# Cross attention: an Exp of its own for each full head, with a negated maximum as bias and a sum

**Trace summary.** How to read it: one execution, slowest core, us unless ns; L and a number is a source line. 1 busy time by engine, 2 the same in 40 slices (tenths; PEclk the granted TensorE clock), 3 DMA queues, 4 the chain that set the end, 5 groups by cost and what they waited for, 6 DMA issues and landing times.

```text
span 289.6 us, 5917 instructions; the slowest of 8 cores (287.4 to 289.6 us)
## 1 busy us (share of the span) xinstructions
PE 274.5 (95%) x1967; PEld 223.8 (77%) x1967; DVE 233.9 (81%) x922; ACT 194.1 (67%) x652; POOL 92.0 (32%) x132
## 2 busy tenths in 40 slices
PE   8999789899999999999999999999999999889994
PEld 4655445668989899999999999899889987556541
DVE  6875979897788898787778779987555599999986
ACT  2488899489888986845437000673699886767753
POOL 1544232565121201521717200412014323012534
PEclk9999799999999999999999999999999999999999
DMA  6996000000000000000000000000000000000011
GB/s 144 253 313 223 1 2 0 1 1 3 0 2 1 2 1 0 2 1 2 0 2 2 1 2 0 0 3 0 2 1 0 3 0 2 1 2 0 1 36 36
DMA packets 4229, 7.61 MB, mean 26 GB/s; under 512 B 479, under 2 KB 2971, under 8 KB 4072
## 3 DMA queue, kind: packets, MB, share of 16 engines
q1 hardware_dynamic: 3480, 6.02, 7.3%
q10 hardware_dynamic: 720, 1.23, 1.6%
HBM read 6.72 MB, written 0.52 MB: 25 GB/s over the span
## 4 chain that ended last, share of the span: by engine, by line
PE 65%; DVE 15%; ACT 8%; DMA 6%; SPq 4%; issue 2%; POOL 0%; DVEq 0%; ACTq 0%
PE PM L649 10%; PE PM L610 5%; PE PM L612 5%; PE PM L611 5%; DMA fb<-in_L_ffn_expert_b_dram 5%; PE PM L583 5%; PE PM L707 5%; PE PM L687 4%; PE PM L580 3%; PE PM L857 3%; PE PM L699 2%; SPq L406 2%; DVE xc L1701 2%; PE PM L516 2%; ACT b_p L926 2%; DVE b_p L1656 2%
## 5 line engine op out<-in xcount | busy, mean ns | idle before, releaser
L649 PE MATMUL PM<-wdn,m_h 128*128 128x128 f32 x256 | 31.7, 275 | 0.0
L649 PEld LDWEIGHTS PM<-wdn,m_h 128*128 128x128 f32 x256 | 30.2, 192 | 0.0
L1036 ACT ACTIVATE m_h<-PM 128x512 f32<-128x512 f32 x32 | 18.3, 597 | 15.3 <-PE PM L612 15.0
L1058 ACT ACTIVATE b_p<-PM,b_nm 128x128 f32<-128x128 f32 x64 | 22.8, 380 | 3.5 <-DVE b_nm L1565 3.4
L1253 POOL TENSOR_TENSOR m_h<-m_h 128x512 f32<-128x512 f32 x16 | 18.4, 1166 | 13.7 <-ACT m_h L1036 13.7
L583 PEld LDWEIGHTS PM<-m_h 77*128 77x128 f32 x144 | 20.3, 191 | 1.4
L583 PE MATMUL PM<-m_h 77*128 77x128 f32 x144 | 20.6, 274 | 0.0
L1538 DVE SCALAR_TENSOR_TENSOR xc<-PM,m_w,xc 128x128 f32<-128x128 f32 x56 | 18.3, 344 | 2.6 <-PE PM L649 2.0
L926 ACT ACTIVATE b_p<-PM,a_nm 128x128 f32<-128x128 f32 x64 | 18.2, 399 | 2.5 <-DVE a_nm L1405 2.4
L610 PE MATMUL PM<-b_xh,wup_h 128*128 128x256 f32 x64 | 19.6, 306 | 0.0
L1240 POOL TENSOR_TENSOR s_rs<-s_ve,mhalf 128x2 f32<-128x2 f32 x12 | 8.6, 714 | 33.6 <-DVE s_ve L1459 33.5
(11 more groups left out here) (308 smaller groups left out, 878.7 us busy)
## 6 DMA issues: line engine op xcount, KB each, us to landing
staging<-in_L_ffn_w_up_dram SPq DMA_DIRECT2D x2, 512.0 KB
wdn<-in_L_ffn_w_down_dram SPq DMA_DIRECT2D x1, 1024.0 KB
m_h<-in_x_dram SPq DMA_DIRECT2D x4, 128.0 KB, 4.8
staging<-in_L_attn_Wq_dram SPq DMA_DIRECT2D x1, 512.0 KB
wo<-in_L_attn_Wo_dram SPq DMA_DIRECT2D x1, 512.0 KB
fw<-in_L_ffn_expert_w_dram SPq DMA_DIRECT2D x1, 512.0 KB
b_p<-in_fused_dram ACTq DMA_DIRECT2D x1, 448.0 KB, 5.5
late<-in_late_dram SPq DMA_DIRECT2D x1, 408.0 KB
```

The costliest lines, as they stand in the source:

```text
L649: last = mm(ch.PB[:, f, (e % 4) * 128:(e % 4) * 128 + 128], ch.m_h[:, 2 * e + k, b * T:b * T + T], wdn[:, 2 * e + k, :], start=(k == 0), s ...
L1036: f(ch.m_hj[:, j, :], ch.PB[:, j % 2, :], ACT.Relu).then_inc(B["relu_r"].sem, 1)
L1058: last = f(ch.b_p[:, j, :], ch.PB[:, h, i * T:i * T + T], ACT.Exp, bias=ch.b_nm[:, j:j + 1], accum_out=ch.b_sum[:, j:j + 1])
```

**Timings so far.**

| | before |
|---|---|
| time, median of 3 runs (lowest to highest) | 292.17 us (291.7 to 294.0) |
| the profiled execution: its time, its span | 291.39 us, 289.6 us |
| spans of the 8 cores | 287.4 to 289.6 us |
| granted TensorE clock, mean by core | 0.993 to 1.000 |
| busy over the span: TensorE / VectorE / ScalarE / GpSimd | 95% / 81% / 67% / 32% |
| chain that ended last: TensorE / VectorE / ScalarE / DMA | 65% / 15% / 8% / 6% |

**Reference program.**

```python
NUM_HEADS = 16
STRIDE_LIST = [1, 2, 4, 8, 1, 2, 4, 8, 1, 2, 4, 8, 1, 2, 4, 8]
scale = 1.0 / HEAD_DIM ** 0.5                 # HEAD_DIM is 8
for h in range(NUM_HEADS):
    s = STRIDE_LIST[h]
    K_h, V_h = K[:, h, ::s, :], V[:, h, ::s, :]
    scores = jnp.einsum('btd,bsd->bts', Q[:, h], K_h) * scale
    attn = jax.nn.softmax(scores, axis=-1)
    head_outs.append(jnp.einsum('bts,bsd->btd', attn, V_h))
out = jnp.stack(head_outs, axis=2).reshape(B, T, D_MODEL) @ Wo.T + bo
...
gate_logits = jax.nn.softmax(x @ gate_w + gate_b, axis=-1)    # 8 experts
weights = gate_logits * (gate_logits >= 0.1)
```

**Patch.** In cross attention the four heads with 77 keys get a ScalarE Exp each, which reads the scores from PSUM, takes the negated maximum of the head as bias and returns the sum through `accum_out`. VectorE's subtraction and sum are left out for that class, and the one Exp over 584 columns becomes six: four of 77 columns, one over the heads with 39 keys (156 columns) and one over the rest (120 columns). The scale of the scores moves to the queries: their eviction gets `scale` and a bias that is scaled beforehand (`bqs` has a second column). In the gate's softmax, the subtraction and the sum on VectorE are left out in the same way, and its one Exp becomes one for each of the two samples. The lists `ORDER` for all four engines are new, from their beginnings on; they hold the same number of steps for each chain as before, but VectorE's two fewer for each.

```diff
--- before.py
+++ after.py
@@ -107,30 +107,30 @@
 ORDER = {
     "pe": (
-        "aaabbabaaccwbabbaacddacbaccbadcbaadbaabdcdbcdbaacbacbbdcdcadabbdcbdcadcaadabbddccacbbbaaddbdaccabaab"
+        "aabbabcabcaabbwacaacbaddaccabbdcabadbadbadccbbcaabcdbacddcdaadbcbdcbcadadabbdacdccabbbaddabdaccabaac"
...
     "act": (
-        "awabbaaacbacdabbacdabaacabcwbdcdbbacbcbdwwdcdabaccdwcaddadbbdacabadbbccbbabacaddcacbdcaccddbdddaacac"
+        "awbabcaaabcabadbacbadababaccwbcbbdcbaddwcdcdaaccbdcdawddwbdbacaababdbccbbaacddaccbacdcabcddbcadadaca"
...
     "dve": (
-        "aawabbwbacwcbwcwaddawcbdaabwdbwbcacawawcadbcdaabbaddaacbawacacaabbbbbcabwddadwabdbbcbcacbccwcbddbdcd"
+        "awaabcbbcacwwbwcwababwadabddbdcwacwaacacdbwwbbdbaaaadadcawcbcababababcadbddawdabbcbcbcccbacwbdwddbcd"
...
@@ -209,7 +209,7 @@
         mhalf = sb("mhalf", [128, GB])
         warm = sb("warm", [128, 1])
         rzb = sb("rzb", [128, 3])
-        bqs, bks = sb("bqs", [128, 1]), sb("bks", [128, 1])
+        bqs, bks = sb("bqs", [128, 2]), sb("bks", [128, 1])
         wvc = sb("wvc", [128, 64])
         woe = sb("woe", [128, 128])
         bvc = sb("bvc", [128, 64])
@@ -319,8 +319,8 @@
 
 
             ch.x_mx, ch.x_sum, ch.x_rs = cb("x_mx", [128, HX]), cb("x_sum", [128, HX]), cb("x_rs", [128, HX])
-            ch.f_l, ch.f_s, ch.f_e, ch.f_g, ch.f_w0, ch.f_w = (
-                room[:, 1536 + i * GB * NE:1536 + (i + 1) * GB * NE].rearrange("p (b e) -> p b e", b=GB) for i in range(6))
+            ch.f_l, ch.f_e, ch.f_g, ch.f_w0, ch.f_w = (
+                room[:, 1536 + i * GB * NE:1536 + (i + 1) * GB * NE].rearrange("p (b e) -> p b e", b=GB) for i in range(5))
             ch.f_mx, ch.f_sum, ch.f_r = cb("f_mx", [128, GB]), cb("f_sum", [128, GB]), cb("f_r", [128, GB])
             ch.f_ws = cb("f_ws", [128, GB])
             ch.f_wd, ch.f_wr = cb("f_wd", [128, GB]), cb("f_wr", [128, GB])
@@ -916,7 +916,7 @@
                     act.wait_ge(query_bias_set, 1)
                     act.wait_ge(*A["qk_ps"].at(1))
                     f(ch.qT[:].rearrange("p b t -> p (b t)"), ch.PA[:, 1, 0:GT], ACT.Identity,
-                      scale=HD0 ** -0.5, bias=bqs[:]).then_inc(A["qT_r"].sem, 1)
+                      scale=HD0 ** -0.5, bias=bqs[:, 0:1]).then_inc(A["qT_r"].sem, 1)
 
 
                 def a_exp(b, t):
@@ -1098,8 +1098,9 @@
                     yield from c_xnT_out(0, ch.x4)
                     yield
                     act.wait_ge(*C["xq_ps"].at(1))
+                    act.wait_ge(query_bias_set, 1)
                     f(ch.qx[:].rearrange("p b t -> p (b t)"), ch.PC[:, 1, 0:GT], ACT.Identity,
-                      bias=vcol[:, V_XBQ:V_XBQ + 1]).then_inc(C["xq_r"].sem, 1)
+                      scale=HDX ** -0.5, bias=bqs[:, 1:2]).then_inc(C["xq_r"].sem, 1)
 
 
                 def c_ctx():
@@ -1122,7 +1123,12 @@
                 def c_sample(b):
                     yield
                     act.wait_ge(*C["ss_r"].at(b + 1))
-                    f(ch.x_p[:], ch.x_p[:], ACT.Exp, scale=HDX ** -0.5).then_inc(C["p_r"].sem, 1)
+                    for i in range(2):
+                        for n in range(2):
+                            f(cls(ch.x_p, 0)[:, i, n, :], keys(ch.PC[:, :, 0:JH], 0)[:, i, n, :], ACT.Exp,
+                              bias=heads(ch.x_mx, 0)[:, i, n:n + 1], accum_out=heads(ch.x_sum, 0)[:, i, n:n + 1])
+                    f(cls(ch.x_p, 1), cls(ch.x_p, 1), ACT.Exp)
+                    f(ch.x_p[:, 4 * PAIR:JX], ch.x_p[:, 4 * PAIR:JX], ACT.Exp).then_inc(C["p_r"].sem, 1)
                     yield
                     act.wait_ge(*C["pt_ps"].at(b + 1))
                     f(ch.x_pt[0:PAIR, 0:4, :].rearrange("p j t -> p (j t)"), ch.PC[0:PAIR, 0, :], ACT.Copy)
@@ -1140,7 +1146,10 @@
                     yield from c_xnT_out(1, ch.x5)
                     yield
                     act.wait_ge(*C["fs_r"].at(1))
-                    f(ch.f_e[:], ch.f_s[:], ACT.Exp).then_inc(C["fe_r"].sem, 1)
+                    for b in range(GB):
+                        last = f(ch.f_e[:, b, :], ch.f_l[:, b, :], ACT.Exp, bias=ch.f_mx[:, b:b + 1],
+                                 accum_out=ch.f_sum[:, b:b + 1])
+                    last.then_inc(C["fe_r"].sem, 1)
                     yield
                     act.wait_ge(*C["fwT_ps"].at(1))
                     f(ch.f_wT.rearrange("p b t -> p (b t)"), ch.PC[0:NE, 1, 0:GT], ACT.Copy).then_inc(C["fwT_r"].sem, 1)
@@ -1650,15 +1659,15 @@
                     yield
                     dve.wait_ge(*C["s_ps"].at(b + 1))
                     for c in range(NCLS):
-                        last = v.tensor_reduce(heads(ch.x_mx, c), xps(c), AX.X, ALU.max)
+                        last = v.tensor_reduce(heads(ch.x_mx, c), xps(c), AX.X, ALU.max, negate=True)
                     yield from steps.then(last)
-                    for c in range(NCLS):
+                    for c in range(1, NCLS):
                         last = v.tensor_tensor(cls(ch.x_p, c), xps(c),
-                                               heads(ch.x_mx, c).unsqueeze(3).to_broadcast([128, 2, 2, NK[c]]), ALU.subtract)
+                                               heads(ch.x_mx, c).unsqueeze(3).to_broadcast([128, 2, 2, NK[c]]), ALU.add)
                     last.then_inc(C["ss_r"].sem, 1)
                     yield
                     dve.wait_ge(*C["p_r"].at(b + 1))
-                    for c in range(NCLS):
+                    for c in range(1, NCLS):
                         last = v.tensor_reduce(heads(ch.x_sum, c), cls(ch.x_p, c), AX.X, ALU.add)
                     yield from steps.then(last)
                     v.reciprocal(ch.x_rs[:], ch.x_sum[:]).then_inc(C["rs_r"].sem, 1)
@@ -1674,11 +1683,9 @@
                     dve.wait_ge(*C["fg_ps"].at(1))
                     yield from st.then(v.tensor_tensor(ch.f_l[:], ch.PC[:, 1, 0:GB * NE].rearrange("p (b e) -> p b e", b=GB),
                                             fgb.unsqueeze(1).to_broadcast([128, GB, NE]), ALU.add))
-                    yield from st.then(v.tensor_reduce(ch.f_mx[:], ch.f_l[:], AX.X, ALU.max))
-                    v.tensor_tensor(ch.f_s[:], ch.f_l[:], bc(ch.f_mx[:], NE), ALU.subtract).then_inc(C["fs_r"].sem, 1)
+                    v.tensor_reduce(ch.f_mx[:], ch.f_l[:], AX.X, ALU.max, negate=True).then_inc(C["fs_r"].sem, 1)
                     yield
                     dve.wait_ge(*C["fe_r"].at(1))
-                    yield from st.then(v.tensor_reduce(ch.f_sum[:], ch.f_e[:], AX.X, ALU.add))
                     yield from st.then(v.reciprocal(ch.f_r[:], ch.f_sum[:]))
                     yield from st.then(v.tensor_tensor(ch.f_g[:], ch.f_e[:], bc(ch.f_r[:], NE), ALU.mult))
 
@@ -1741,7 +1748,8 @@
 
                 yield
                 dve.wait_ge(early_loaded, 16)
-                v.tensor_scalar(bqs[:], vcol[:, V_BQ:V_BQ + 1], HD0 ** -0.5, None, ALU.mult).then_inc(query_bias_set, 1)
+                v.tensor_scalar(bqs[:, 1:2], vcol[:, V_XBQ:V_XBQ + 1], HDX ** -0.5, None, ALU.mult)
+                v.tensor_scalar(bqs[:, 0:1], vcol[:, V_BQ:V_BQ + 1], HD0 ** -0.5, None, ALU.mult).then_inc(query_bias_set, 1)
                 yield
                 dve.wait_ge(values_loaded, 16)
                 v.tensor_tensor(lam_pr[:], lam_in[:, 0::2, :], lam_in[:, 1::2, :], ALU.mult).then_inc(set_vec, 1)
```

More of the change, by code:

```diff
@@ L115 @@
+        "ddcccbbacdabddccdbacdabcaadabdcbdbdcabcdcadcbdaddbacabaacbdbcbcdbacccadbdadbcdadbacaabdbcbacdccaacdb"
+        "aaadabadcdadbbaabccabbcdccbbaacdcdbcbdadbadacbabddbcaabbbbcddbcaacbdacaccacdbbaddbcbdacadbabdbadadad"
+        "bcacbaacbbabcbcbccabcbcdcdbccaddcadcdcdbdabcdababcddadbddbdcaddcaabcacdbbcdcaabdcadcabcbdbdbadcdddaa"
+        "ccbacddcdbadbcbacacadbcbabadbadcdccbbcbadaadbdaccdacbbabcddbdccbcdcdddcdd"
     ),
     "act": (
-        "awabbaaacbacdabbacdabaacabcwbdcdbbacbcbdwwdcdabaccdwcaddadbbdacabadbbccbbabacaddcacbdcaccddbdddaacac"
@@ L118 @@
-        "dababbdcbbcacaccbdadbdcbdadcaacbdbaadbbcdcbaccacbdadbdcbdcaadacababddbcccabbdcaaacaaddaaadbaaabdbbdc"
-        "bbbccbcbdbddbccbdddcddcdcdacdcdcbaaabbabacbadbabbaacccbbacddacdbcadbcddbdacacddabcbcabdcaadbadcbcabc"
-        "bdadcadcabcdcdbddbbacadccdacbdbadbcacbacdbdcdbdcdcd"
+        "awbabcaaabcabadbacbadababaccwbcbbdcbaddwcdcdaaccbdcdawddwbdbacaababdbccbbaacddaccbacdcabcddbcadadaca"
+        "bdbabdcdabcbaccaddbcdbdabcadacabcdbabdbccdabcacabcdbddbcdaacdacababdbdcbcdcaacbacdaadaaddabdabcacabb"
@@ L121 @@
+        "baccbbcdcbcdbbcbdbdcddccdadcddbddaacababbbadabaccbcbcaabcbdcddadcabddabccdabaccadbdbcbaddbdaacacbbdc"
+        "dadcbaacdacbcdbbadbacdaccbcbdabddcadbcacbddcdbcdcdd"
     ),
     "pool": (
-        "abcabdabaccbdcdaadbabcbadccdbadbccddabcdabcdaaabaacdcbbbbdaccddcdbcddacabbacbadbcdcdabcaadbababbccdd"
-        "ccdd"
+        "abcabbadcbacdcdadababcbdcacddabbccddabcdabcdaabcadaabcbbbaccacdddbdbcdacdbacbdacbdcdabcaadaabbbbcccc"
+        "dddd"
     ),
     "dve": (
-        "aawabbwbacwcbwcwaddawcbdaabwdbwbcacawawcadbcdaabbaddaacbawacacaabbbbbcabwddadwabdbbcbcacbccwcbddbdcd"
```

(8 more changed lines are left out.)

**After the run.** Slower: a run takes 1.9% more time than it did.

The changed kernel takes 297.54 us (296.36 to 297.7, 4 runs) where the kernel before took 292.0; the ratio is 1.0186, with a 95% interval of 1.0154 to 1.0218. It is slower by 1.9%.

The account below looks back on a forecast made before the run. VectorE, busy 22.4 of 22.8 us in cross attention, was taken as the bound there, passing to ScalarE; of the 2.3 us TensorE leaves, 1.5 to 2 were expected: 292.2 minus 1.7 gives 290.5 us, range 286.5 to 295.0.

Parts of the forecast that it names:

- VectorE is the bound, and its relief is worth the time that TensorE left (1.5 to 2 us): Cross attention behind 241 us: VectorE's work falls by some 6 us; of 2.3 us TensorE leaves, 1.5 to 2 are won.
- A sample's own path hardly changes (1.05 more, 0.94 less): Each cross attention sample: ScalarE's Exps add 1.05 us, VectorE's dropped subtraction and sum take off 0.94 us.
- The bound passes to ScalarE, 24.0 us in a stretch of 22.8: Cross attention behind 241 us: ScalarE's added 6.8 us make it need 24.0 us, so it replaces VectorE as bound.
- The new lists can put part of ScalarE's work into its idle time before 241 us: Before cross attention's last stretch: the new order starts part of ScalarE's work early; no separate size given.
- The strongest way to the other side: ScalarE can't start earlier, its 24.0 us delay evictions TensorE awaits, plus tail waits: about 295.5 us; slower by over 1%: 0.23.

Follow-up runs that it names:

- run 26: Not a run's label but a count: the unchanged kernel before was run 26 times beside the experiments; its median time is 292.0 us.

**Why the prediction was wrong.**

The forecast was 290.5 us, in a range of 286.5 to 295.0; the kernel took 297.54 us.

**The main cause.** The kernel is slower because each sample's softmax now holds ScalarE 1.63 us in place of some 0.62, ahead of the transposes of the probabilities for which TensorE waits, and none of the two orders tried hides it, while the work taken off VectorE bought next to nothing. With the order of the kernel before kept and only VectorE relieved (its subtraction and sum of the four full heads left out, one Exp as before), the ratio to the kernel before was 0.9975 (291.25 us). With the six Exps added to that, it was 1.0274 (301.1 us): 8.7 us, for 8 x 1.0 us of work on an engine that had idled 5.3 of the 20 us from 242 us on (core 3 of the kernel before). Not all of this is waiting: seven of the eight cores also lost TensorE's clock, and the one that kept it took 4.9 us more than with the relief alone.

With the new lists the same addition costs 2.7 us: the relief alone stands at 1.0094 (295.1 us), the changed kernel at 1.0186. So the new lists bring down the price of the Exps, and they have a price of their own, 3.5 us with the relief alone (1.0094 less 0.9975), in which the gate's new softmax is included. It can hardly be the larger part: from the last product of the output projection to the last expert product these two kernels took 16.5 us with it and 17.0 without (medians over the cores). The sum is 0.7 us gained, 3.5 and 2.7 us lost, 5.4 us in all. How much is "the lists" and how much "the Exps" depends on which is put in first. The new lists with the old softmax of cross attention took 301.8 us (1.0329), so in these lists the new softmax is a gain: the relief is worth more there than the Exps cost, in part because with the old softmax TensorE's clock fell on seven of eight cores.

**"VectorE is the bound, and its relief is worth the time that TensorE left (1.5 to 2 us)": mis-sized.** The work was taken off nearly as reckoned: VectorE's busy time in the 22.8 us stretch fell from 22.4 to 17.5 us (16.4 forecast). But leaving out the subtraction and the sum alone, in the old order, brought 0.7 us (ratio 0.9975, 0.9952 to 0.9998), although VectorE had been busy 22.4 of 22.8 us. The Trainium skill, in "Perfetto Trace Analysis", section "Identifying the Most-Contended Engine", advises to optimize the engine with the highest occupancy first; by that rule VectorE was the engine to relieve, and here the measurement decides against it. TensorE did not wait for VectorE's share of the work: its wait for the Exps between 242 and 262 us was 1.5 us before and 1.4 us with the relief alone (core 3), and the last scores product still started at 256.0 us, where it started at 256.1 without (medians over the cores).

**"A sample's own path hardly changes (1.05 more, 0.94 less)": the step that failed.** It set a lengthening of one step against a shortening of others that do not count alike. The transposes need the subtraction and the Exp, and not the sum, so at most 0.47 of the 0.94 us could come off the path for which TensorE waits; and even that brought nothing there, as the wait of 1.4 us shows. The 1.05 us did count. In the old order, on the one core that kept its clock (core 4), the five samples behind the end of self attention took 16.4 us with the six Exps (243.1 to 259.5 us) and 14.0 us with the one (242.3 to 256.3), 0.5 us more a sample, so about half of the 1.05 us showed in the time and the rest was hidden. On the same core TensorE waited 4.8 us for the last of the Exps between 242 and 272 us, against 1.4 us with the one Exp. In the new lists a sample takes 3.3 us behind 242 us with the relief alone already, and 3.4 with the Exps; there the order sets most of it.

The sum lies on a second branch, to the reciprocals, beside the transposes. It is not free either: when in the changed kernel the sums went back to VectorE, TensorE's wait for the Exps fell from 1.1 to 0.2 us, ScalarE's wait for the reciprocals rose from 0.4 to 1.7 us (core 3, 242 to 262 us), and the kernel took the same time (297.81 us).

**"The bound passes to ScalarE, 24.0 us in a stretch of 22.8": right in the load, wrong as a bound.** The load for each sample was as reckoned (1.63 us against 1.65), and ScalarE did become nearly full (9.88 of 10 us from 252 to 262 us on core 3). But with the sums given back to VectorE it was busy 8.52 us there and the time stayed. A sum over one engine's work gave a lower bound of the stretch and could not say what the waits in a fixed order add. The Trainium skill, in "Perfetto Trace Analysis", section "Optimizing Scalar/DVE Operations", states a data-access overhead for each instruction and that grouping into larger operations can improve throughput when the engine is saturated. The trace agrees on the cost: four Exps of 77 columns, 308 in all, hold ScalarE for 1.22 us with sums and 0.83 us without (0.21 us apart), where one Exp of all 584 columns lasts 0.69 us. What a grouping of the six Exps would bring no run shows; sparing the sums, from 1.22 to 0.83 us, brought nothing in the time.

**"The new lists can put part of ScalarE's work into its idle time before 241 us": wrong in its direction.** They start one sample's scores fewer in 234 to 242 us (4 products in place of 8 on core 3), so six samples lie behind the end of self attention in place of five, and the last expert product starts at 288.2 us in place of 283.8. With the relief alone, where ScalarE has its old load, the new lists do the same, and the kernel is 3.5 us slower than with the old ones.

**The strongest way to the other side was the right one, and too small.** It named ScalarE and evictions that TensorE waits for, with 295.5 us. It left out two things: the sample put behind 242 us, and a slowest core that is further from the others. The median core's span went from 288.6 to 292.8 us in the profiles, 4.2 us, and the slowest from 289.6 to 295.9, 6.3 us. On that core the first tokens landed 5.78 us after their load was issued, against 3.57 us on core 3, and from 10 to 20 us its clock was low. First core 5, then core 3 (stretch and length; busy us and count of TensorE, its weight loads, VectorE, ScalarE and GpSimd; granted clock, DMA share, GB/s):

```profile
10.00:20.00 10.00, 9.92 (x43) 6.96 (x44) 7.00 (x26) 5.06 (x18) 5.14 (x6) 0.83 0.95 268
```

```profile
10.00:20.00 10.00, 9.88 (x59) 5.89 (x58) 7.94 (x25) 6.40 (x21) 6.89 (x8) 1.00 0.95 249
```

Such a core, 3.1 to 3.4 us over the median, shows in three of the changed kernel's four executions (in the fourth it is 1.6 us). The kernel before has them too, but rarely: beside the experiments it was run 26 times, with the slowest core 0.4 to 4.0 us over the median core, 1.4 us in the middle, and over 2.6 us twice. Whether the new lists cause it stays open: with the old lists and the relief alone one core's first scores product was 2.1 us late too, the new lists with the relief alone showed no core more than 2.4 us over the median in four executions, and with the old order put back in the first 66 us (297.64 us) two of six executions still had a core 2.7 us or more over it.

**What to carry to other kernels.**

A busy engine is not a bound as long as the next unit's work waits on a chain of steps: before moving work from one engine to another, draw the path of one unit up to the step that the next engine waits for, with its branches, and do not set a gain on one branch against a loss on another. Here the Exp lay on the path that TensorE waited for; the sum lay on the branch beside it. Where one order per engine is fixed at build time, a microsecond more for each sample on an engine with idle time can still cost much of its sum (8 us of added work cost 4.9 us on the core that kept its clock, and 8.7 us in the time of the kernel), and a new order may win back only part of it; try the part that is to pay (here VectorE's relief alone, 0.7 us) by itself first.

**What was not expected of the hardware.**

Short waits of TensorE can cost twice. In the old lists with the six Exps its products thinned out from 74 to 53 in ten microseconds (core 3, 242 to 252 us), and then the granted clock fell to 0.59 from 262 to 272 us, on core 0 to 0.50 from 267 to 272 us; the two levels between which such means lie are 2.4 and 1.2 GHz. Seven of eight cores took 2.8 to 6.5 us more than the one that kept its clock. The Trainium skill, in "TensorE: Matmul & The Clock Gate", Part 1, states that a gate sets this clock by how busy TensorE has been recently; the trace agrees in that the fall stood behind the thinned-out stretch. The stretch with 53 products was not idle for long at once: the longest wait for the Exps was 1.9 us. Which core falls the thinning alone does not say. Core 4 had 63 and 61 products in the two stretches of ten microseconds from 242 us on and kept 1.00; core 0 had 63 in the first, like core 4, and fell to 0.66 in the second.

The new lists with the new softmax had 65 and 79 products there on core 3 and kept 1.00, but on cores 4 and 6 the clock was 0.83 from 262 to 272 us. The new lists do not hold the clock by themselves: with the old softmax of cross attention it fell on seven of eight cores, and with VectorE's relief alone it stayed at 1.00 from 242 to 272 us on all eight. Cores of the changed kernel with a mean clock of 1.000 took 291.1 to 292.6 us, against 293.0 us of the one such core with the old lists and the six Exps. So a good part of the 2.6 us between these two kernels is likely clock; no run here separates it.
